# A graph network's weighting stages on source-minus-destination features, with chained head products, stored masks and runs completed in layer 2

**Profile.** The page is one execution under the profiler, slowest core; times in us unless marked ns, Lnnn a source line. Parts: engine busy times, 40 slices in busy tenths (PEclk is TensorE's granted clock), DMA queues, the critical chain, the costliest instruction groups (busy, mean ns, idle before and its releaser), DMA issues. The chain is left out here.

```text
span 3584.4 us, 49697 instructions
## 1 busy us (share of the span) xinstructions
PE 2306.0 (64%) x12774; PEld 1800.5 (50%) x12774; DVE 2391.0 (67%) x5295; ACT 1381.9 (39%) x3737; POOL 2126.8 (59%) x1609
## 2 busy tenths in 40 slices
PE   0556566627888855877771888885343332798895
PEld 0555555524454445867761445444333332667663
DVE  3656556567999963222226999996476766688883
ACT  0222222214555512433431555550344443466662
POOL 2777777504666615755530566660788884288887
PEclk9766666558999987767665999998666665688886
DMA  2566666603444478999980333338877874887761
GB/s 59 155 185 180 181 179 189 183 11 94 112 112 112 109 184 204 283 275 263 273 247 16 105 110 110 110 92 221 194 199 183 206 186 132 198 194 182 184 162 33
DMA packets 200904, 574.22 MB, mean 160 GB/s; under 512 B 110035, under 2 KB 117428, under 8 KB 181626
## 3 DMA queue, kind: packets, MB, share of 16 engines
q1 hardware_dynamic: 109078, 509.46, 52.5%
q0 software_dynamic: 89600, 62.77, 8.9%
q10 hardware_dynamic: 2148, 1.08, 0.1%
HBM read 366.48 MB, written 211.20 MB: 161 GB/s over the span
## 5 line engine op out<-in xcount | busy, mean ns | idle before, releaser
L784 POOL DMA_INDIRECT out_rows<-aggr_out_row,aggr_index x400 | 533.3, 1333 | 377.4 <-issue 246.3
L806 DVE TENSOR_REDUCE aggr_part<-aggr_prod 125x96 f32<-125x768 f32 x400 | 585.9, 1465 | 0.1
L856 ACT ACTIVATE aggr_prod<-aggr_dst_v,aggr_alpha_c 125x96 f32<-125x96 f32 x1600 | 413.3, 341 | 398.7 <-PE aggr_dst_v L889 346.2
L454 POOL DMA_INDIRECT first_pairs<-in_x,first_index x400 | 484.4, 1211 | 134.9 <-issue 117.0
L886 PE MATMUL aggr_src_v<-all_w_heads,aggr_xT 96*125 96x384 f32 x800 | 339.1, 506 | 17.2 <-DMA aggr_xT<-pairT 17.2
L1399 POOL DMA_INDIRECT out<-edges_final,edges_index x200 | 295.8, 1479 | 76.7 <-issue 70.0
L1052 POOL DMA_INDIRECT second_row_edge<-out_rows,second_index x200 | 286.6, 1433 | 73.7 <-issue 55.6
L1194 POOL DMA_INDIRECT nodes_src_row<-out_rows,nodes_index x200 | 284.9, 1425 | 73.8 <-issue 55.6
L889 PE MATMUL aggr_dst_v<-all_w_heads,aggr_xT 96*125 96x384 f32 x800 | 326.8, 491 | 0.0
L875 PEld LDWEIGHTS aggr_sums<-aggr_part,aggr_same 125*125 125x125 f32 x800 | 117.9, 186 | 338.3 <-issue 212.2
L1220 PE MATMUL nodes_turned<-all_eye,nodes_row 125*96 125x125 f32 x400 | 84.6, 403 | 292.3 <-DMA nodes_row<-out_rows 291.0
(11 more groups left out here) (230 smaller groups left out, 5816.9 us busy)
## 6 DMA issues: line engine op xcount, KB each, us to landing
aggr_xT<-pairT SPq DMA_DIRECT2D x40, 937.5 KB
norm_row<-out_rows SPq DMA_DIRECT2D x40, 840.0 KB
aggr_dst_row<-in_dst SPq DMA_DIRECT2D x40, 610.4 KB
h0T<-first_normT_node SPq DMA_DIRECT2D x20, 937.5 KB, 9.5
pairT<-first_normT_edge SPq DMA_DIRECT2D x20, 937.5 KB, 13.4
second_resT_node<-h0T SPq DMA_DIRECT2D x20, 937.5 KB
second_resT_edge<-pairT SPq DMA_DIRECT2D x20, 937.5 KB
x1T<-second_resT_node SPq DMA_DIRECT2D x20, 937.5 KB, 20.7
```

Of the source, the lines that this page charges most:

```text
L454: pool.indirect_dma_start(pairs[b][:, j, :], None, A["x"], bass.IndirectOffsetOnAxis(index[b][:, j:j + 1], 0)).then_inc(gathered[b], 16)
L784: pool.indirect_dma_start(K.out[l][:, :], bass.IndirectOffsetOnAxis(index[b][:, j:j + 1], 0), out_row[b][:, j, :], None, bounds_check=N - ...
L806: nc.vector.tensor_reduce(part[q][:, :], prod[q][:, :, :].rearrange("p k f -> p f k"), AX.X, ALU.add).then_inc(part_ready, 1)
L856: last = nc.scalar.activation(prod[q][:, H + h, :], dst_v[s][0:P, h * D:(h + 1) * D], ACT.Copy, scale=alpha[b][:, H + h, j:j + 1])
```

**Starting point.**

| | us |
|---|---|
| median of 3 runs (range) | 3565.38 (3564.62 to 3579.78) |
| profiled execution: span of its records | 3584.4 |

**Reference program.**

```python
def _gat_layer(x, src, dst, W, a_src, a_dst, b):       # src, dst: edges, then one loop for each node
    h = (x @ W).reshape(N, H, D)
    e = leaky_relu(alpha_src[src] + alpha_dst[dst], 0.2)
    p = exp(e - segment_max(e, dst)[dst])
    alpha = p / (segment_sum(p, dst)[dst] + 1e-16)
    msg = h[src] * alpha[:, :, None]
    return segment_sum(msg, dst).mean(axis=1) + b

h = relu(layernorm(x))
for l in range(2):
    out = _gat_layer(h, ...)
    h = relu((out - mu) / sqrt(var + 1e-5) * gamma + beta) + h
x = x + h
h = relu(layernorm(x))
aggr = segment_sum(h[src] + edge_attr, dst)
return x + (1 + eps) * h + relu(aggr @ W1 + b1) @ W2 + b2
```

**Modification.**

- `aggregate`: a difference source minus destination is formed for a chunk. TensorE multiplies it by the head weights (384 columns), and the destination by the mean of the heads (96 columns). ScalarE weights two heads. VectorE chains three multiply-adds and one add for a tile, two tiles interleaved, where one multiplication, one reduction and half of two mask builds stood. There are 4 PSUM buffers of values and 4 of sums, sums follow three tiles behind, and the loops are written out. The scatter reads its indices from `tail_i` directly.
- `first_layer`: VectorE builds both masks of a chunk, and they are stored to HBM (1.25 MB a chunk); `aggregate` of both layers loads them.
- With the weights adding up to one over a whole run, the destination's value enters at the run's end alone (`tail_c`). The difference needs complete destination rows, so layer 2 completes rows whose run goes on in a later tile: `batch_norm` of layer 1 first computes the rest of each tile's last run, and `second_layer` adds it with a second matmul for each of 10 destination tiles a chunk. The loops of `second_layer` are written out.
- `prepare` makes the additional lists.

```diff
 # aggregate, VectorE
-    nc.vector.tensor_tensor(prod[q][:, 0:H, :], src_v..., bc(alpha[b][:, 0:H, j]...), ALU.mult)
-    nc.vector.tensor_reduce(part[q][:, :], prod[q][:, :, :].rearrange("p k f -> p f k"), AX.X, ALU.add)
-    # masks(c, b, j): two is_equal of 2 tiles, for every second tile
+    def difference(c):
+        dve.wait_ge(loaded[b], c // 2 * 16 + 16)
+        wait(dve, value_done, (c - 1) * ET)
+        nc.vector.tensor_tensor(diff[b][:, :], xT[b][:, 0:EDGES_C], xT[b][:, EDGES_C:COLS],
+                                ALU.subtract).then_inc(diff_ready, 1)
+    for t in range(0, EDGE_TILES, 2):
+        if j == 4 and c + 1 < CHUNKS:
+            difference(c + 1)
+        for k, u in enumerate(two):
+            dve.wait_ge(value_done, u + 1)
+            dve.wait_ge(prod_ready, u + 1)
+            nc.vector.scalar_tensor_tensor(acc[q], value[q][0:P, 0:D], weight(0, u), prod[q][:, 0, :], ALU.mult, ALU.add)
+        # each of the next for both tiles, behind a wait for the step before of its tile:
+        #   acc += value[D:2 * D] * weight(1, u);  acc += value[V:V + D] * K.tail_c[:, u:u + 1]
+        #   part = acc + prod[q][:, 1, :]   (also waits for sums_done of tile u - 4)
 # aggregate, ScalarE
+    act.wait_ge(value_done, t + 1)
+    wait(act, part_ready, t - BANKS + 1)
+    for k in range(2):
+        last = nc.scalar.activation(prod[q][:, k, :], value[q][0:P, (2 + k) * D:(3 + k) * D], ACT.Copy,
+                                    scale=weight(2 + k, t))
+    if t >= LAG:
+        out(t - LAG)
 # aggregate, TensorE (LAG = 3, BANKS = 4)
+    def values(t):
+        wait(pe, part_ready, t - BANKS + 1)
+        nc.tensor.matmul(value[q][0:P, 0:V], lhsT=diff[b][:, j * P:(j + 1) * P], rhs=K.w[l][:, :], ...)
+        nc.tensor.matmul(value[q][0:P, V:V + D], lhsT=xT[b][:, (ET + j) * P:(ET + j + 1) * P], rhs=K.w_bar[l][:, :], ...)
+    for t in range(EDGE_TILES + LAG):
+        if t >= LAG:
+            in_tile(t - LAG)        # waits for part_ready of that tile; matmul with same
+        if t < EDGE_TILES:
+            values(t)
+        if t >= LAG:
+            from_before(t - LAG)    # waits for out_evac of the tile before it; matmul with carry
 # aggregate, GpSimd
-    pool.tensor_copy(index[b][:, :], K.tail_i[:, bass.ds(c * ET, ET)])
+    pool.indirect_dma_start(K.out[l][:, :], bass.IndirectOffsetOnAxis(K.tail_i[:, t:t + 1], 0), out_row[b][:, j, :], ...)
 # aggregate, SyncE: in place of dst_row
+    dma_rows(sp, flat(same[b][:, :, :]), K.same[c], masks_in[b])
+    dma_rows(sp, flat(carry[b][:, :, :]), K.carry[c], masks_in[b])
 # first_layer, VectorE, behind statistics of the nodes
+    def masks(c):
+        wait(dve, row_loaded, c * 16 + 16)
+        for k, number in enumerate((K.dst_f, K.prev_last)):
+            wait(dve, mask_out[k], c * 32)
+            nc.vector.tensor_tensor(mask[k][:, :, :], dst_row[:, :, :], bc(number[:, ...], [P, ET, P]), ALU.is_equal)
 # batch_norm of layer 1, ahead of its loop
+    # load the first and last row of each tile, 20 transposes, a scan over 200 tiles from the back
+    # (rest = first row of the next tile, or its own rest where that tile is one run), 20 transposes to K.rest
 # second_layer, destination tiles (turn_group) and VectorE
-    last = nc.tensor.transpose(out, rows[:, j, :], K.eye[:, :])
+    nc.tensor.matmul(out, lhsT=rows[:, j, :], rhs=K.eye[:, :], start=True, stop=False)
+    nc.tensor.matmul(out, lhsT=K.rest[:, c, :], rhs=open_run[b][:, j, :], start=False, stop=True)
+    nc.vector.scalar_tensor_tensor(open_run[b][:, :, :], dst_row[b][:, :, :], K.next_first[:, c:c + 1],
+                                   K.block[:, :, :], ALU.is_equal, ALU.mult)      # once a chunk, 10 x 1250
```

More of the change, by code:

```diff
@@ L59, in over_chunks, with all_chunks @@
             body(i * buffers + b, b, i)
+def all_chunks(eng, body):
+    for c in range(CHUNKS):
+        body(c, c % 2, c // 2)
 def earlier(c, b, j, k):
@@ L282, in _ @@
             pe.wait_ge(pool_mask, 1)
+            pe.wait_ge(sel_ready, 5)
+            nc.tensor.matmul(firsts[0:D, 0:EDGE_TILES], lhsT=pick_first[:, :], rhs=K.dst_f[:, :], start=True, stop=True)
             nc.tensor.matmul(mlp0[0:D, 200:400], lhsT=pick[:, :], rhs=K.dst_f[:, :], start=True, stop=True).then_inc(pe_s, 1)
@@ L380, in first_layer @@
     with Stage(nc, "first") as st:
-        pair, bank, sem, sems = st.pair, st.bank, st.sem, st.sems
+        sb, pair, bank, sem, sems = st.sb, st.pair, st.bank, st.sem, st.sems
         NODE, EDGE = 0, 1
@@ L390, in first_layer @@
         index = pair("index", [P, TILES], i32)
+        dst_row = sb("dst_row", [P, ET, P], i32)
+        mask = [sb(n, [P, ET, P]) for n in ("same", "carry")]
         turned = [bank(f"turned{k}") for k in range(4)]
@@ L393, in first_layer @@
         logit = [bank("logit0"), bank("logit1")]
+        row_loaded, masks_ready, same_out, carry_out = (
+            sem(n) for n in ("row_loaded", "masks_ready", "same_out", "carry_out"))
+        mask_out = [same_out, carry_out]
         x_loaded, gathered = sems("x_loaded"), sems("gathered")
@@ L407, in store_raw, with store_masks @@
                 dma_rows(sp, K.raw_pairs[c], flat(pairs[b][:, :, :]), raw_stored[b])
+            def store_masks(c):
+                for k, out in enumerate((K.same, K.carry)):
+                    wait(sp, masks_ready, c * 2 + (k + 1))
+                    sp.sem_inc(sp_go, 1)
+                    dma_rows(sp, out[c], flat(mask[k][:, :, :]), mask_out[k])
             def store_nodes(c, b):
@@ L437, in _ @@
             store_edges(CHUNKS - 1, 1)
+            for s in mask_out:
+                sp.wait_ge(s, 32 * CHUNKS)
             for b in range(2):
@@ L724, in aggregate @@
     V = H * D
+    BANKS = 4
+    LAG = 3
     with Stage(nc, f"aggr{l}") as st:
@@ L727, in aggregate @@
         xT = pair("xT", [D, COLS])
-        dst_row = pair("dst_row", [P, ET, P], i32)
+        diff = pair("diff", [D, EDGES_C])
         same = pair("same", [P, ET, P])
         carry = pair("carry", [P, ET, P])
[L731 to L734, removed]
+        prod = [sb(f"prod{k}", [P, 2, D]) for k in range(BANKS)]
@@ L735, in aggregate @@
+        acc = [sb(f"acc{k}", [P, D]) for k in range(BANKS)]
+        part = [sb(f"part{k}", [P, D]) for k in range(BANKS)]
         out_row = pair("out_row", [P, ET, D])
[L736 to L743, removed]
@@ L744, in aggregate @@
-        pool_go, index_ready, blank, sp_go = (sem(n) for n in ("pool_go", "index_ready", "blank", "sp_go"))
+        value = [bank(f"value{k}") for k in range(BANKS)]
+        sums = [bank(f"sums{k}") for k in range(BANKS)]
+        loaded, masks_in, stored, scattered = (sems(n) for n in ("loaded", "masks_in", "stored", "scattered"))
+        diff_ready, value_done, prod_ready, acc_ready, part_ready, sums_done, out_evac, blank = (
+            sem(n) for n in ("diff_ready", "value_done", "prod_ready", "acc_ready", "part_ready", "sums_done",
+                             "out_evac", "blank"))
@@ L745, in aggregate, with weight, store @@
         block = st.enter_context(nc.Block())
+        def weight(h, t):
+            return K.alpha_flat[:, h, t:t + 1]
         @block.sync
         def _(sp):
-            def store(c, b):
-                wait(sp, out_evac, c * ET + ET)
-                sp.sem_inc(sp_go, 1)
+            def store(c):
+                b = c % 2
+                sp.wait_ge(out_evac, (c + 1) * ET)
                 dma_rows(sp, K.out_pairs[l][c], flat(out_row[b][:, :, :]), stored[b])
-            def body(c, b, i):
-                wait(sp, dst_done, (c - 1) * ET)
-                sp.sem_inc(sp_go, 1)
+            for c in range(CHUNKS):
+                b = c % 2
+                wait(sp, value_done, (c - 1) * ET)
@@ L757, in body @@
                 sp.dma_start(xT[b][:, :], K.pairT[l][c]).then_inc(loaded[b], 16)
[L758 to L766, removed]
+                wait(sp, sums_done, (c - 1) * ET)
@@ L767, in _ @@
+                dma_rows(sp, flat(same[b][:, :, :]), K.same[c], masks_in[b])
+                dma_rows(sp, flat(carry[b][:, :, :]), K.carry[c], masks_in[b])
+                if c:
+                    store(c - 1)
+            store(CHUNKS - 1)
             for b in range(2):
                 sp.wait_ge(stored[b], 32 * CHUNKS // 2)
-        def place(b, j):
-            return (b * ET + j) % 4
         @block.gpsimd
         def _(pool):
[L776 to L793, removed]
@@ L794, in _ @@
+            for t in range(EDGE_TILES):
+                b, j = t // ET % 2, t % ET
+                pool.wait_ge(out_evac, t + 1)
+                pool.indirect_dma_start(K.out[l][:, :], bass.IndirectOffsetOnAxis(K.tail_i[:, t:t + 1], 0),
+                                        out_row[b][:, j, :], None, bounds_check=N - 1,
+                                        oob_is_err=False).then_inc(scattered[b], 16)
             for b in range(2):
@@ L809, in masks @@
[L809 to L825, removed]
```

(103 more changed lines are left out.)

148 lines of the change are left out of this document (85 added, 63 removed).

**Outcome.** New time over old: 1.1165, so slower.

The changed kernel takes 3987.89 us (median of four runs, 3976.24 to 3989.70) against 3567.39 us (four runs): a ratio of 1.1165, with a 95% interval of 1.1138 to 1.1192. It is 420 us slower. The span of the profiled execution is 3985.2 us, 400.8 us more than before, and its mean granted clock is 0.623 instead of 0.777. The span of the execution profiled before is 17 us above the median time of its kernel, so the spans differ by less than the times.

A forecast was written before the change was run, and what follows sets the result against it. The weighting stages, paced by VectorE before, were to be bound by the loop of four buffers at about 1.8 us a tile. 3565 - 132 + 35 + 15 + 7 = 3490 us, range 3410 to 3575.

The forecast's parts named there:

- 57 us of costs elsewhere: Outside the weighting stages: 35 us in the first layer, 15 in the second, 7 for preparing and the rest of the runs.
- Weighting stages, 132 us saved at 1.85 us a tile: Weighting stages of both layers: a tile falls from 2.18 to 1.85 us, saving 0.33 us for each of 400 tiles.
- The loop of four buffers at about 1.8 us a tile: Weighting stages: a pair's second tile waits for the previous pair's first sum; 3.6 us a pair over TensorE, ScalarE and VectorE.
- The fall of the clock: Weighting stages: TensorE waits in every pair, its clock falls towards 0.64 to 0.69, about 3620 us; chance of slower 0.12.
- Second layer, 15 us: Second layer: 30 more matmul passes a chunk on a TensorE busy 364 of 480 us cost some 15 us.
- First layer, 35 us: First layer: about 2.7 us of VectorE mask building a chunk stretches GpSimd's gathers, delaying it about 1.8 us a chunk.

**Why the prediction was wrong.**

The forecast was 3490 us, the sum of 132 us saved in the weighting stages and 57 us of costs elsewhere. Of the 498 us that it missed, 366 lie in the weighting stages, which lost 234 us, and 132 in the second layer.

- *Weighting stages, 132 us saved at 1.85 us a tile: the step that failed.* It took TensorE's durations from the stage before, at a granted clock of 1.00. The stages became 117 us longer each, because the clock stayed at 0.50 from their first product to their last: the wide product (384 columns) took 1.54 us instead of 0.83, and TensorE needed 2.54 us a tile. That is the main cause of the outcome. With eight wide products in a row at the start of each stage and no pause at the chunk borders, the clock stayed at 1.00 and a stage took 357 us; without those eight, the same work took 510 us at 0.50. Over the two stages that is 306 of the 313 us between the two kernels.
- *The loop of four buffers at about 1.8 us a tile* was right where the clock was up: about 350 us for the 200 tiles, 1.75 us each, TensorE waiting for VectorE's sums in every pair. In the kernel as changed that loop never bounded anything.
- *The fall of the clock was named as the way to slower,* with the waits of every pair as its reason and about 3620 us. The reason was wrong. Where TensorE did wait in every pair, 64 of 345 us, the clock stayed at 1.00. In the kernel as changed it hardly waited apart from the chunk borders, and with the wide product doubled it showed no idle time in 745 us and still had 0.50. What was missing is work that raises the clock. The kernel before opened the stage with six wide products in a row, and the clock rose in the fifth; when it fell once more in layer 1, it rose again in the ordinary order of the tiles, two wide products and two narrow ones. The change set a narrow product (96 columns) behind each wide one, at the start and in every tile. The kernel before with only its destination product cut from 384 to 96 columns lost the clock too, and took 3702 us instead of 3565. The runs show that a row of wide products at the start is enough as long as no long pause follows; what it is in the mix of a tile that raises the clock or fails to stays open.
- *Pauses: the forecast had no term for them.* The difference of the next chunk stands in VectorE's order before the sums that TensorE waits for, and waits for features that land some 6 us later. Moving it four tiles later took 113 us off the kernel at the low clock, 57 us of the 117 us a stage. With the eight wide products but the difference in its old place, the clock rose, was lost in the first pause of 5.9 us, and the kernel took 3972.5 us. So the eight products alone were worth 15 us, little more than the 13 us by which runs of the changed kernel differ, the move alone 113, and both together 427.
- *Second layer, 15 us: the other failing term, off by ten.* It was taken for bound by its transfers (DMA share 0.96) with room on TensorE (364 of 480 us), and the 15 us had no working. The 30 additional passes a chunk filled that room and more: at the 0.35 us that the passes of the completion took, 600 of them are an estimated 210 us, and the room was 116. TensorE was busy for 617 of 635 us, the DMA share fell to 0.82, and the stage grew by 147 us. With the completion alone left out the kernel took 3841.7 us, 146 us less.
- *First layer, 35 us:* the mechanism was right, the size too large; the stage grew by 16 us. Of the 400 gathers 16 began while a mask build was running and took 1.80 us instead of 1.21, which is 9.5 us, or 0.5 us a chunk where 1.8 was forecast. The other 7 us lie behind the last gather, where profiles of the same code differ by up to 10 us, so they are not shown to come from the change.

With the clock up and the pauses gone, the kernel took 3561 us, 13 us less than the kernel before in one execution of each: the weighting stages then gain 187 us, more than was forecast, and the second layer takes 147 of them back. That kernel without the completion's additional passes was not run.

On the clock the Trainium skill bears in two places. "TensorE: Matmul & The Clock Gate", section "What's actually happening", says that the lower level is the default and that activity lifts it. In the kernel before the start of the stages agrees, with 0.50 up to the fifth product and 1.00 behind it; but 745 us of records without idle time at 0.50 show that a TensorE that looks busy in the profile need not be lifted. The same page of the Trainium skill, section "HAM oscillation", says that waits for transfers throw the clock back, and that the next stretch starts slow. The pause of 5.9 us agrees, with one difference: here the clock did not come back for 520 us.

**What to carry to other kernels.**

Durations of TensorE hold only for the clock at which they were taken: before a stage is given less or narrower work, look at where its clock rose and what TensorE did just before. A change that makes the bound engine cheaper should be judged again with TensorE at its lower level. The price stood in the trace before: at the start of the stage wide products followed each other every 1.28 us at 0.50, and a little later every 0.68 us at 1.00. Where a stage begins with mixed products, a few wide ones in a row at its start and no long pause behind them can be worth far more than they cost, 7.3 us for 153 us a stage here. And a stage that is bound by transfers has only as much room on TensorE as its idle time there: multiply the additional passes by the time of one before calling them cheap.

**What the runs showed of the hardware.**

- Work that keeps a raised clock need not raise a low one. The same tiles ran at 1.00 for 345 us with TensorE 81% busy, and at 0.50 for 500 us with TensorE 99.9% busy.
- Less TensorE work made a kernel slower by 138 us (the narrow destination product), because its clock never rose.
- An indirect DMA of GpSimd that begins while a mask build or a long addition runs on VectorE ends only some time behind it. In the first layer 16 gathers, begun beside mask builds of 1.46 us, took 1.80 us on average; in the second layer before the change 22 of 200, begun beside additions of 2.76 us, took 2.56 to 3.66 us. All 38 ended 1.08 to 1.10 us behind the end of the operation, and nearly all the others took 1.21 us. So the second layer's mean of 1.44 us is a mixture of the two.
